# Attention stage: where the four value-product runs of a step stand among its six visits

**Profile.** How to read it: one execution, slowest core, us unless ns; L and a number is a source line. 1 busy time by engine, 2 the same in 40 slices (tenths; PEclk the granted TensorE clock), 3 DMA queues, 4 the chain that set the end, 5 groups by cost and what they waited for, 6 DMA issues and landing times.

```text
span 487.4 us, 13500 instructions
## 1 busy us (share of the span) xinstructions
PE 475.2 (97%) x4523; PEld 325.1 (67%) x4524; DVE 373.6 (77%) x688; ACT 353.3 (72%) x769; POOL 334.9 (69%) x424
## 2 busy tenths in 40 slices
PE   8999999999999999999999999999999999999995
PEld 3455554554544545455543599999999999877772
DVE  7998789999999998999992376666666666367875
ACT  2578888788878888888887676666666666467672
POOL 6677735534689888898888548777787876674632
PEclk9999999999999999999999999999999999999999
DMA  6557433311212655422111222222222224183742
GB/s 195 179 151 221 180 135 127 113 67 52 105 40 96 213 181 194 130 95 100 62 41 62 61 68 79 72 70 81 70 70 76 65 70 146 44 237 111 213 148 68
DMA packets 55900, 54.68 MB, mean 112 GB/s; under 512 B 8432, under 2 KB 42576, under 8 KB 55600
## 3 DMA queue, kind: packets, MB, share of 16 engines
q1 hardware_dynamic: 50736, 44.12, 29.2%
q0 software_dynamic: 4544, 9.35, 5.8%
q10 hardware_dynamic: 576, 0.62, 0.4%
HBM read 20.77 MB, written 18.68 MB: 81 GB/s over the span
## 4 chain that ended last, share of the span: by engine, by line
PE 76%; POOL 9%; ACT 5%; DVE 4%; issue 3%; DMA 2%; SPq 1%; DVEq 0%; POOLq 0%; ACTq 0%
PE av_bank L1000 13%; PE st_banks L973 12%; PE av_bank L1203 11%; POOL sorted_x L711 4%; PE mx_pair L1188 4%; PE mx_pair L1190 4%; PE mx_pair L1189 4%; ACT probs L1410 3%; PE st_banks L870 2%; PE st_banks L1188 2%; PE st_banks L1190 2%; PE st_banks L1189 2%; PE st_banks L1171 2%; DVE neg_max L1749 2%; PE av_bank L1015 2%
## 5 line engine op out<-in xcount | busy, mean ns | idle before, releaser
L1749 DVE TENSOR_REDUCE neg_max<-mx_pair 128x2 fp32r<-128x256 f32 (+3 forms) x256 | 200.8, 817 | 20.6 <-PE mx_pair L957 15.2
L1410 ACT ACTIVATE probs<-st_banks 128x512 f32<-128x512 f32 (+1 forms) x384 | 178.1, 531 | 39.1 <-PE st_banks L973 37.6
L973 PE MATMUL st_banks<-q_st,k_st 32*128 32x384 f32 (+3 forms) x512 | 112.4, 392 | 3.3 <-DVE neg_max L1749 0.5
L973 PEld LDWEIGHTS st_banks<-q_st,k_st 32*128 32x128 f32 x512 | 57.8, 182 | 76.5 <-ACT probs L1410 56.1
L814 POOL DMA_INDIRECT y_tok<-y_sb,y_rows x78 | 77.5, 994 | 44.1 <-issue 31.1
L1000 PE MATMUL av_bank<-probs,v_wide 128*18 128x128 f32 (+2 forms) x1272 | 93.7, 385 | 0.0
L947 PE MATMUL mx_pair<-k_st,q_st 31*128 31x256 f32 (+3 forms) x512 | 88.7, 383 | 0.6 <-DVE neg_max L1749 0.5
L711 POOL DMA_INDIRECT sorted_x<-xn_rows,slot_idx x64 | 63.0, 984 | 13.5 <-issue 12.9
L1203 PE MATMUL av_bank<-edn,hidT 128*128 (+1 forms) x468 | 58.6, 275 | 0.0
L1203 PEld LDWEIGHTS av_bank<-edn,hidT 128*128 128x128 f32 (+1 forms) x468 | 55.3, 191 | 0.3 <-issue 0.2
L670 POOL TENSOR_SCALAR_AFFINE_SELECT probs<-probs 128x1024 f32<-128x1024 f32 x32 | 35.3, 1103 | 28.1 <-ACT probs L1410 27.9
(11 more groups left out here) (230 smaller groups left out, 894.1 us busy)
## 6 DMA issues: line engine op xcount, KB each, us to landing
sorted_x<-zeros SPq DMA_DIRECT2D x13, 387.0 KB, 3.3
xg<-sorted_x SPq DMA_DIRECT2D x39, 129.0 KB, 2.2
q_st<-q_hi SPq DMA_DIRECT2D x14, 256.0 KB
k_st<-k_hi SPq DMA_DIRECT2D x14, 256.0 KB
picked<-y_tok SPq DMA_DIRECT2D x14, 256.0 KB, 3.9
egu<-in_e_gu SPq DMA_DIRECT2D x2, 1408.0 KB, 7.1
x_all<-in_x SPq DMA_DIRECT2D x8, 256.0 KB, 3.6
q_st<-m_sq SPq DMA_DIRECT2D x128, 2.0 KB
```

The costliest lines, as they stand in the source:

```text
L973: ins = pe.matmul(st_banks[:, i % 3, lo:lo + w], k_st[buf][32 * j:32 * j + 32, g, kb * P:(kb + 1) * P], q_st[buf][32 * j:32 * j + 32, g, k ...
L1410: act.activation(dst, src, ACT.Exp, scale=SCALE).then_inc(st_free, 1)
L1749: ins = dve.tensor_reduce(neg_max[:, g, 0, h:h + 2, qb], mx_pair[i % 2][:, :, lo:lo + (qb + 1) * P], AX.X, ALU.max, negate=True)
```

**Timings so far.**

| what | before |
|---|---|
| time, median of 3 runs | 490.8 us |
| the profiled execution: its time, its span | 489.14 us, 487.4 us |
| busy in the span: PE, DVE, ACT, POOL | 97%, 77%, 72%, 69% |
| 60 to 100 us: PE, DVE, ACT, POOL busy of 40 us | 39.77, 36.54, 33.55, 20.30 us |
| 140 to 180 us: PE, DVE, ACT, POOL busy of 40 us | 39.52, 36.82, 33.43, 34.64 us |
| all value products (L1000) | 1272 matmuls, 93.7 us busy, 35.8 to 277.1 us |
| row maxima (L1749) | 256 reductions, 200.8 us busy |
| scatters (L711) | 64, 63.0 us busy, 139.1 to 270.5 us |
| granted TensorE clock | 1.00 of full in every slice |

**Task.**

```python
x  = L0_attn_x                                # (8, 512, 128) float32
xn = _layernorm(x, axis=-1)
# attention: 16 heads of 8 features
h = xn @ W1 + b1
q, k, v = ...                                 # (8, 16, 512, 8) each
w = jnp.einsum('bhqd,bhkd->bhqk', q, k) / dk
w = softmax(w * mask - (1.0 - mask) * NEG_BIG, axis=-1)   # causal
a = jnp.einsum('bhqk,bhkd->bhqd', w, v)       # the value products
attn = a @ Wp + bp
# a mixture of 8 experts, two for each token, and one shared expert
x = x + attn + _ffn(xn, ...)
```

**Modification.** The runs behind the first and the second visit become one behind the first visit (key block 0 whole, and key block 3), and those behind the third and the fifth become one behind the third (key blocks 1 and 2). Key block 0 goes in one product of 512 queries a head in place of two of 256. Nothing else changes; the value products of the last step, behind the loop, stay.

```diff
--- before.py
+++ after.py
@@ -1051,7 +1051,8 @@
                 if s > 0 and not unit(s, 0):
                     keep_awake(empty, 1)
                 if valued:
-                    values(s - 1, 0, slice(0, S // 2))
+                    values(s - 1, 0)
+                    values(s - 1, 3)
                 if scored:
                     scores(s, (2,))
                 if unit(s, 1):
@@ -1066,9 +1067,6 @@
                     keep_awake(spare, AWAKE)
                 if s > 0 and not unit(s, 1):
                     keep_awake(empty, 1)
-                if valued:
-                    values(s - 1, 0, slice(S // 2, S))
-                    values(s - 1, 3)
                 if paired(s):
                     turn(s)
                 if scored:
@@ -1087,6 +1085,7 @@
                     keep_awake(empty, 1)
                 if valued:
                     values(s - 1, 1)
+                    values(s - 1, 2)
                 if scored:
                     scores(s, (6,))
                 if unit(s, 3):
@@ -1127,8 +1126,6 @@
                     keep_awake(spare, AWAKE)
                 if s > 0 and not unit(s, 4):
                     keep_awake(empty, 1)
-                if valued:
-                    values(s - 1, 2)
                 if scored:
                     scores(s, (10,))
                 if unit(s, 5):
```

**After the run.** The edit cost 6.4% of the run time.

The changed kernel took 521.5 us (median of 4 runs, 519.2 to 526.9) against 490.8 us for the kernel before: a ratio of 1.064, 95% interval 1.058 to 1.071. It is 31 us slower, outside the predicted range.

What follows compares the result with a forecast made beforehand. The prediction took VectorE's waits for TensorE to bound the early gain and GpSimd to set the pace from step 13: 1.5 us early and 1 us later, 490.8 - 2.5 = 488.3 us, range 484.5 to 492.3.

Steps and rivals of the forecast that it cites:

- The cheaper runs: TensorE's value products: two runs of about 1.11 us, 2.22 in place of 2.76, saving 0.54 us a step.
- Idle time as a bound: VectorE's 5.1 us of waiting for TensorE (60 to 139 us) and GpSimd's 2.9 us for exponentials limit the gain.
- Earlier scores only lengthen its queue.: From step 13 to the last scatter GpSimd sets the pace, so this stretch gives back 1 us, at most 3.
- Bunched visits: Visits four to six come bunched and wait for VectorE; only a third of the earlier gain expected, 1.5 us.
- its way to a slower kernel: The 1.11 us run and 1.1 us projection starve VectorE by 0.3 us more a step in twelve steps: about 494 us.
- The place: The longer run behind the third visit, with the projections behind the fourth, outlasts the two pairs that VectorE may hold.

**Why the prediction was wrong.**

The forecast was 488.3 us, a small gain; the changed kernel took 521.5 us against 490.8. In the attention, TensorE works in 32 steps of six visits. A visit computes two score tiles for ScalarE, which reads them out of three PSUM banks, and a unit of tiles for VectorE, which takes row maxima out of two pairs of banks. A run is a group of value products, which need none of these banks.

The main cause is that the value products were the work that TensorE did while it waited for score banks. In the kernel before, a run stood behind four of the six visits of a step. A visit with a run on each side took 0.50 us, because ScalarE and VectorE emptied the banks behind the run. With two merged runs, visits two and three follow each other, and so do five, six and one. Visits two and three then took 1.66 us in place of 1.0, visits five, six and one 2.5 us in place of 1.9, and in turn the two readers stood empty during part of each run of 1.20 us. At full clock four steps took 33.16 us in place of 29.82: 0.83 us a step. The 31 steps that were measured one by one lost 29.1 us, of which by estimate 23.5 us are this loss and 5.6 us the fall of TensorE's granted clock.

- **The cheaper runs.** The prediction expected 0.54 us less work a step on TensorE, from a fixed cost of 0.25 us a run. The direction was right, the size not: a merged run took 1.20 us and not 1.11, so that the saving was 2.76 - 2.40 = 0.36 us.
- **Idle time as a bound.** This is the step that failed. The prediction bounded the effect by the time for which VectorE and GpSimd waited before (5.1 us, 2.9 us), and put at nothing what TensorE itself would wait for ScalarE's three banks once visits follow each other without a run between them; a wait for VectorE's pairs it counted only as a gain not made. Such a bound holds for a gain alone. The runs showed 0.66 us more in visits two and three and 0.63 us more in visits five, six and one, against 0.36 us saved; over 60 to 260 us VectorE's waits for TensorE grew from 10.2 to 31.3 us.
- **"Earlier scores only lengthen its queue."** The prediction took the scores to come earlier, and GpSimd to hide whatever happened from step 13 on. They came later. In the stretch for which it had counted 2.9 us of waiting for the exponentials of GpSimd's largest mask (139 to 234 us before, 151 to 258 us in the changed kernel), this wait became 14.3 us. GpSimd hid nothing: steps 20 to 23 lost 0.83 us each, the first twelve steps 0.67 us each, all at full clock. An engine with little slack can hide a gain ahead of it, but not a loss.
- **Bunched visits.** The prediction said that visits four to six would come bunched and wait for VectorE, and that the long run behind the third would starve it. It counted this as two thirds of a small gain not made, and in its way to a slower kernel as 0.3 us a step in twelve steps, 494 us. The direction of this was right, the size was off by a factor of 2.8 a step, and the loss was there in each of the 31 steps. ScalarE was left out. With the exponentials cut to half of their columns the changed kernel took 507.6 us, with the maxima cut to half 508.8 us, and with both 495.2 us: 0.31, 0.28 and 0.70 us less a step (the kernel before gained 0.28 from both edits).
- **The place.** It looked to the third visit, ahead of the projections. With the merge behind the first visit alone a step took 0.52 us more (the kernel 509.4 us), with the merge behind the third alone 0.32 us more (509.7 us): the first was the dearer one.
- **The clock.** It wasn't considered. The profile before shows 1.00 in every window. The changed kernel averaged 0.979; in eight steps at a lowered clock it lost about 5.6 us beyond the 0.83 us each, and from 250 to 310 us the windows show 0.89 and 0.91. Behind the last of these steps the profiled execution is another 4.6 us longer, 231.9 in place of 227.3 us, with 0.92 in its first 20 us and 0.99 after. What share of this the clock has was not measured.

What the runs leave open is the half of the 0.83 us that stays when both exponentials and maxima cover only half of their columns (0.41 us a step; so lightened, the changed kernel took 495.2 us and the kernel before 484.8 us). The trace shows the round trip of a bank in it, 0.97 us from the start of the first tile to that of the fourth, made of a matmul of 0.50 us and a read of 0.38 us and what lies between; no run with another number of banks tested that this is all of it.

Nor was the length of a run told apart from the spread of the runs. Two kernels that put a part of a visit inside each merged run took 576.5 us and 551.7 to 633.0 us, through broken visits and a low clock, and so tell nothing on this.

The Trainium skill says under "PSUM Bottleneck" in TensorEngine Tiling (Array Packing) that tiling makes TensorE faster but not the evacuation of its results, which can then become the limit. The traces agree as far as the readers go: halving their work brought the changed kernel from 521.5 to 495.2 us. They add that the order of the work on TensorE bears on it: with the four runs apart, the same readers allowed 490.8 us.

**What to carry to other kernels.**

On an engine that feeds two readers through few banks, independent work between the groups that need the banks covers their waits. Here merging it saved 0.18 us for each run dropped and exposed waits of 0.6 to 0.7 us. Before moving such work, count for each stretch without it how many tiles it asks for against how many banks there are, here four tiles on three banks. Idle time read from a profile may bound what a change can win, but not what it can lose.

**What the runs showed of the hardware.**

- The granted clock fell while TensorE was busy for most of the time: 8.37 of 9.42 us in the step in which it first fell, against 7.98 of 8.46 us for the same step before, at 1.00. The busy share of a step doesn't tell it: two steps later TensorE was busy for 8.29 of 9.91 us, at 1.00. Under "A second HAM failure mode: psum-queue depth-cycling", the page TensorE: Matmul & The Clock Gate of the Trainium skill tells of a kernel in which short idle times between groups of matmuls, while cycling through banks, made the clock swing between its two levels. The trace agrees in part: the clock fell in the attention stage and next to it, where TensorE goes round its banks, no single wait of TensorE between 60 and 260 us was longer than 0.8 us, and with both readers light the attention steps were all at 1.00. That the short waits are the cause was not tested.
- A low clock stayed although TensorE was busy. In the kernel with one score tile inside each run it was 0.50 from 160 to 220 us with TensorE busy for 59.64 of 60 us, and a step took 12 to 15 us, where steps 20 to 23 of the same kernel, at 1.00, took 8.3 to 9.8. Why it stayed is open.
- A lone score tile of 512 columns between two runs of products cost 0.43 us, where two such tiles and a unit of maxima together take 0.50 us.
